# Row tiles made of two 64-row blocks, and a new order of stages, in a two-layer sparse graph attention kernel

**Trace summary.** One profiled execution on the slowest core, in us unless ns is written; L12 is line 12 of the kernel. 1 busy time (PEld: TensorE's weight loads), 2 busy tenths in 40 slices (PEclk: granted clock), 3 DMA queues, 4 the chain that ended last, 5 costly groups with the idle time before them and its releaser, 6 DMA issues. The chain is left out here.

```text
span 438.8 us, 5476 instructions
## 1 busy us (share of the span) xinstructions
PE 253.4 (58%) x1394; PEld 177.0 (40%) x1394; DVE 306.4 (70%) x865; ACT 166.4 (38%) x473; POOL 214.7 (49%) x327
## 2 busy tenths in 40 slices
PE   0408776756766386759848887705108514486580
PEld 0306553434534264447636664403006312264350
DVE  2996999989799589997996786932125513748682
ACT  5422645530483247624522544100100312627544
POOL 7275446637416673722478411477725773164100
PEclk9999969665866589857967998557557855686796
DMA  8969366617736833610174400244422542142201
GB/s 300 353 150 360 140 194 225 224 56 234 244 108 186 294 104 122 177 45 25 53 197 110 133 2 26 65 114 113 108 59 70 131 112 68 49 116 70 67 25 54
DMA packets 24517, 57.95 MB, mean 132 GB/s; under 512 B 6592, under 2 KB 14912, under 8 KB 22432
## 3 DMA queue, kind: packets, MB, share of 16 engines
q0 software_dynamic: 10032, 31.77, 26.4%
q1 hardware_dynamic: 14448, 25.77, 16.7%
HBM read 53.20 MB, written 4.33 MB: 131 GB/s over the span
## 5 line engine op out<-in xcount | busy, mean ns | idle before, releaser
L1051 POOL DMA_INDIRECT e_ring<-table,e_col_i x78 | 74.6, 956 | 55.7 <-PE e_pl L1399 24.2
L1051 POOL DMA_INDIRECT e_ring<-in_kv,e_col_i x78 | 78.9, 1011 | 43.1 <-issue 22.7
L1425 PE MATMUL e_po<-e_weighted,e_sel_edges 128*128 128x264 f32 x158 | 48.0, 457 | 14.3 <-DVE e_weighted L1699 14.2
L1406 PE MATMUL e_po<-e_mean_row,e_diagonal 128*128 128x264 f32 x64 | 25.8, 497 | 40.0 <-issue 24.0
L1469 DVE RECIPROCAL e_rden<-e_po 128x8 f32<-128x8 f32 x32 | 6.6, 206 | 57.4 <-remote 42.7
L1425 PEld LDWEIGHTS e_po<-e_weighted,e_sel_edges 128*128 128x128 f32 x158 | 34.7, 229 | 24.0 <-DVE e_weighted L1699 17.3
L1501 DVE MAX8 e_raw<-e_search 128x8 bf16<-128x256 bf16 (+1 forms) x88 | 41.6, 515 | 1.2
L1371 PE MATMUL e_pq<-e_left,e_sel_rows 128*128 128x256 bf16 x156 | 39.6, 351 | 0.0
L1699 DVE TENSOR_TENSOR e_weighted<-e_ring,e_pc 128x528 f32<-128x528 f32 (+1 forms) x42 | 27.1, 681 | 12.6 <-remote 5.1
L1144 ACT ACTIVATE e_search<-e_search 128x2048 bf16<-128x2048 int32 x16 | 30.6, 1912 | 13.4 <-DVE e_raw L1501 5.5
L1406 PEld LDWEIGHTS e_po<-e_mean_row,e_diagonal 128*128 128x128 f32 x64 | 12.5, 230 | 47.1 <-issue 46.1
(11 more groups left out here) (221 smaller groups left out, 604.9 us busy)
## 6 DMA issues: line engine op xcount, KB each, us to landing
e_search<-in_adj SPq DMA_DIRECT2D x16, 1024.0 KB
table<-e_hx SPq DMA_DIRECT2D x16, 136.0 KB
e_ring<-in_kv SPq DMA_DIRECT2D x1, 2112.0 KB, 13.2
out<-e_prod SPq DMA_DIRECT2D x16, 128.0 KB
e_ring<-in_kv,e_col_i POOLq DMA_INDIRECT x78, 4.0
e_ring<-table,e_col_i POOLq DMA_INDIRECT x78
e_xres<-in_x SPq DMA_DIRECT2D x2, 512.0 KB, 9.5
e_xres<-in_x SPq DMA_DIRECT2D x3, 256.0 KB, 9.6
```

The costliest lines, as they stand in the source:

```text
L1051: nc.gpsimd.indirect_dma_start(out=rings[layer][:, q % RING[layer], :], out_offset=None, in_=kv if layer == 0 else table, in_offset=bass.I ...
L1406: nc.tensor.matmul(po[n % 2][:, 0:CV], diagonal[:, n % 3, :], mean_row[:], start=True, stop=False)
L1425: last = nc.tensor.matmul(po[n % 2][:, 0:CV], selection(layer, q, 1)[:, 0, :], weighted[plan.weighed_into(b)][:, j * CV:(j + 1) * CV], sta ...
```

**Old kernel.**

| what | value |
|---|---|
| time, median of 3 runs | 438.35 us (434.06 to 442.06) |
| profiled execution, its own time | 440.06 us |
| its span | 438.8 us |
| DVE busy | 306.4 us (70%), 865 instructions |
| PE busy | 253.4 us (58%) |
| POOL busy | 214.7 us (49%), 327 instructions |
| ACT (ScalarE) busy | 166.4 us (38%) |
| mean granted clock of PE | 0.758 |

**Computes.**

```python
def _L0_gnn_ref(x1, x2, v, adj):
    q = x1.reshape(n, 8, -1).transpose(1, 0, 2) * SCALE      # k from x2, vv from v likewise
    scores = jnp.where(adj > 0, jnp.einsum('hnd,hmd->hnm', q, k), NEG_FILL)
    out = jnp.einsum('hnm,hmd->hnd', jax.nn.softmax(scores, axis=-1), vv)
    return out.transpose(1, 0, 2).reshape(n, -1)
def _L1_gnn_ref(x, adj, W_w, W_b, a):
    h = (x @ W_w.T + W_b).reshape(Bn, H, D)
    e = jax.nn.leaky_relu(s_src[:, None, :] + s_dst[None, :, :], negative_slope=0.2)
    e = jnp.where(adj[:, :, None] == 0, jnp.float32(-1000000000.0), e)
    attn = jax.nn.softmax(e, axis=1)
    return jax.nn.elu(jnp.einsum('ijh,jhd->ihd', attn, h).reshape(Bn, H * D))
x = _layernorm(x + _L0_gnn_ref(x, L0_gnn_x2, L0_gnn_v, adj))
x = _layernorm(x + _L1_gnn_ref(x, adj, L1_gnn_W_w, L1_gnn_W_b, L1_gnn_a))
```

**Change tried.** Rows are dealt to tiles as pairs of 64-row blocks, a dense block with a less dense one; chunks, runs of the search, groups and kept candidates are set anew for these tiles (75 chunks instead of 78, 13 in the big tile instead of 16). Loads of adj, loads of x, stores of the table and stores of the output become two transfers of 64 rows each; x of the groups from the third on is loaded from within the list of stages. The rank of a stage is lowered by 0.2 times the length of the chain of stages that follows from it. The distances that `select` compares (`far`) are bf16 instead of f32. The mean of V no longer waits for the weights, which now come behind it. Times in the model of the order are adjusted in many places; most of these lines are left out here.

```diff
+BLOCK = 64
+TILES = ((0, 12), (1, 6), (2, 5), (3, 30), (4, 13), (7, 8), (9, 14), (10, 11), (15, 27), (16, 26), (17, 23), (18, 24), (19, 22), (20, 31), (21, 25), (28, 29))
-CHUNKS = (16, 8, 6, 5, 5, 4, 4, 4, 4, 4, 3, 3, 3, 3, 3, 3)
-SEGS = (16,) + (8,) * 7 + (4,) * 8
+CHUNKS = (13, 8, 7, 5, 5, 5, 4, 4, 3, 3, 3, 3, 3, 3, 3, 3)
+SEGS = (16, 16, 8, 8) + (4,) * 8 + (2, 2, 4, 2)
-GROUPS = ((1,), (0,), (10, 11, 12, 13), (6, 7, 8, 9), (4, 5), (2, 3), (14, 15))
-KEEP = (24, 0, 16, 16, 24, 24, 16)
+GROUPS = ((2,), (0,), (8, 9, 10, 11), (6, 7, 12, 13), (3, 4, 5), (1,), (14, 15))
+KEEP = (24, 0, 16, 16, 24, 32, 16)
+FORESIGHT = 0.2
...
+    def chains(self, followers):
+        open_ends = {stage: len(followers.get(stage, [])) for stage in self.stages}
+        done = [stage for stage, n in open_ends.items() if n == 0]
+        chain = {}
+        for stage in done:
+            engine, time, _, after, lag, _, _ = self.stages[stage]
+            chain[stage] = time + max((chain[f] + (0.0 if self.stages[f][0] == engine else lag) for f in followers.get(stage, [])), default=0.0)
+            for a in after:
+                open_ends[a] -= 1
+                if open_ends[a] == 0:
+                    done.append(a)
+        return chain
...
+        chain = self.chains(followers)
+        ranks = {stage: rank - FORESIGHT * chain[stage] for stage, (_, _, rank, *_) in self.stages.items()}
...
-            stage = min((st for st in able[engine] if earliest(st) <= begin), key=lambda st: self.stages[st][2])
+            stage = min((st for st in able[engine] if earliest(st) <= begin), key=ranks.get)
...
-            put("DVE", 0.115 * m + 0.05, rank, ("select", k, i, c, m), ("far", k, i, c, m))
+            put("DVE", 0.04 * m + 0.06, rank, ("select", k, i, c, m), ("far", k, i, c, m))
...
-    put("PE", 2.2, 0.0, ("sum_w",), ("w",))
+    put("PE", 2.2, 0.0, ("sum_w",), ("w",), ("copy_mean", 0))
...
-        put("PE", 2.6, 0.0, ("mean_v", j), ("v",), ("copy_w",))
+        put("PE", 3.9 if j < 3 else 2.6, 0.0, ("mean_v", j), ("v",))
...
-        far = search_flat[:, 3 * N:4 * N].rearrange("p (i n) -> p i n", i=2)
+        far = search_flat[:, 3 * N:4 * N].bitcast(BF16).rearrange("p (i n) -> p i n", i=2)
...
-                sp.dma_start(adj_tile[:, k % 2, :], adj[t * P:(t + 1) * P, :]).then_inc(adj_loaded[k % 2], 16)
+                for i in range(1 if k < 2 else 2):
+                    sp.dma_start(adj_tile[half_of(i), k % 2, :], adj[rows_of(t, i), :]).then_inc(adj_loaded[k % 2], 16)
...
-                sp.dma_start(xres[:, k0:k0 + n, :], x[t0 * P:(t0 + n) * P, :].rearrange("(t p) c -> p t c", p=P)).then_inc(x_loaded[g], 16)
+                for j, t in enumerate(GROUPS[g]):
+                    for i in range(2):
+                        sp.dma_start(xres[half_of(i), plan.k0[g] + j, :], x[rows_of(t, i), :]).then_inc(x_loaded[g], 16)
...
-            for g in range(2, NG):
-                load_x(g)
             for stage in stages:
...
+                elif stage[0] == "x" and stage[1] >= 2:
+                    load_x(stage[1])
...
-                    sp.dma_start(table[t * P:(t + 1) * P, :], hx[:, k % 2, :]).then_inc(table_stored[k % 2], 16)
+                    for i in range(2):
+                        sp.dma_start(table[rows_of(t, i), :], hx[half_of(i), k % 2, :]).then_inc(table_stored[k % 2], 16)
...
-                    sp.dma_start(out[t * P:(t + 1) * P, :], y_out[:, k % 2, :]).then_inc(out_stored[k % 2], 16)
+                    for i in range(2):
+                        sp.dma_start(out[rows_of(t, i), :], y_out[half_of(i), k % 2, :]).then_inc(out_stored[k % 2], 16)
...
             own = Steps(act, s("act_step"))
+            for k in range(2):
+                act.dma_start(adj_tile[half_of(1), k, :], adj[rows_of(plan.order[k], 1), :]).then_inc(adj_loaded[k], 16)
...
                 elif stage[0] == "sum_w":
-                    pe.wait_ge(s("const_ready"), N_CONST)
+                    pe.wait_ge(s("mean_ready"), 1)
...
                     if j == 0:
-                        pe.wait_ge(s("w_ready"), 3)
+                        pe.wait_ge(s("const_ready"), N_CONST)
                         pe.wait_ge(s("v_loaded"), 16)
```

More of the change, by code:

```diff
@@ L174, in found_by @@
             return g + (q - self.q0[g]) // 4 + 1
-        return g + 1 + (3 if g > BIG_GROUP else 0)
+        return g + 1 + ((self.C[BIG_GROUP] - 1) // 4 if g > BIG_GROUP else 0)
     def ended_in(self, layer, g, i):
@@ L252, in listed @@
         g = plan.group_of_q(q)
-        return ("find_big", (q - plan.q0[g]) // 4 * 4 + 3) if g == BIG_GROUP else ("find", g)
+        return ("find_big", min((q - plan.q0[g]) // 4 * 4 + 3, plan.C[g] - 1)) if g == BIG_GROUP else ("find", g)
     def turned(layer, q):
@@ L276, in list_stages @@
             for p in range(parts_of[k]):
-                time = (3.0 if big else 0.8 if parts_of[k] == 4 else 1.35) + (1.3 if p == 0 else 0.0) + ((1.1 if KEEP[g] == 16 else 1.7) if p == parts_of[k] - 1 else 0.0)
+                time = (3.35 if big else 0.8 if parts_of[k] == 4 else 1.3) + (1.25 if p == 0 else 0.0) + (2.5 if big else (0.45 * (KEEP[g] // TOP)) if p == parts_of[k] - 1 else 0.0)
                 kept_free = g and not big and p == parts_of[k] - 1
@@ L282, in list_stages @@
         put("PE", 0.5, rank, ("prefix", g), ("sign", k0 + n - 1), listed(plan.q0[g] - 1) if g else None)
-        put("DVE", 0.6, rank, ("place", g), ("prefix", g), ("count", g))
-        put("DVE", 0.35 if g == BIG_GROUP else 0.7, rank, ("pack", g), ("place", g), last_rows(k0 + n - 1))
+        put("DVE", 0.5, rank, ("place", g), ("prefix", g), ("count", g))
+        put("DVE", 0.35 if g == BIG_GROUP else 0.6, rank, ("pack", g), ("place", g), last_rows(k0 + n - 1))
         if g != BIG_GROUP:
@@ L299, in list_stages @@
                 put("ACT", 0.65, rank, ("copy_big", c), ("move_big", c), ("find_big", c - 2) if c >= 2 else None)
-                put("DVE", 0.65, rank, ("find_big", c), ("copy_big", c))
+                put("DVE", 0.62, rank, ("find_big", c), ("copy_big", c))
     def gather_stages(layer, g):
@@ L320, in edge_stages @@
             for i, (c0, m) in enumerate(plan.batches[0, g]):
-                put("PE", 0.42 * m, rank, ("queries", g, i), ("left_2", g), ("move", g), scored(b0 + i - 2) if b0 + i >= 2 else None)
+                put("PE", 0.36 * m, rank, ("queries", g, i), ("left_2", g), ("move", g), scored(b0 + i - 2) if b0 + i >= 2 else None)
             for i in range(0, nb, 2):
@@ L324, in edge_stages @@
                 c = some[-1][0] + some[-1][1]
-                put("DVE", 0.67 * sum(m for _, m in some) + 0.1, rank, ("score", 0, g, i), ("queries", g, i + len(some) - 1), ("gather", 0, plan.q0[g] + c - 1),
+                put("DVE", 0.62 * sum(m for _, m in some) + 0.05, rank, ("score", 0, g, i), ("queries", g, i + len(some) - 1), ("gather", 0, plan.q0[g] + c - 1),
                     ("turn", 0, g - 2) if g >= 2 else None)
@@ L328, in edge_stages @@
         else:
-            put("DVE", 0.65, early, ("score", 1, g), ("copy_src", g), ("gather", 1, (plan.q0[g] + plan.C[g] - 1) | 1), ("turn",) + divmod(n - 2, NG))
+            put("DVE", 0.65, early, ("score", 1, g), ("copy_src", g), ("gather", 1, min((plan.q0[g] + plan.C[g] - 1) | 1, NQ - 1)), ("turn",) + divmod(n - 2, NG))
             scores = ("score", 1, g)
@@ L336, in edge_stages @@
         put("PE", 0.7, early, ("turn", layer, g), scores, one_before and ("weigh",) + where[one_before - 1], listed(NQ - 1) if n == NG - 1 else None)
-        put("DVE", 2.2 if g == BIG_GROUP else 1.5, early, ("scan", layer, g), ("turn", layer, g), last_pens("copy_pens", g), ("exp",) + divmod(n - 1, NG) if n else None)
+        put("DVE", 2.0 if g == BIG_GROUP else 1.4, early, ("scan", layer, g), ("turn", layer, g), last_pens("copy_pens", g), ("exp",) + divmod(n - 1, NG) if n else None)
         put("ACT", 0.35, early, ("exp", layer, g), ("scan", layer, g), ("back",) + divmod(n - 1, NG) if n else None)
@@ L342, in edge_stages @@
             had = plan.place_before(b)
-            put("DVE", 0.36 * m, rank - 0.1, ("weigh", layer, g, i), ("back", layer, g), ("sums",) + where[plan.reporting(had)] if had is not None else None)
+            put("DVE", 0.34 * m, rank - 0.1, ("weigh", layer, g, i), ("back", layer, g), ("sums",) + where[plan.reporting(had)] if had is not None else None)
             firsts = [plan.k0[g] + j for j, t in enumerate(GROUPS[g]) if c0 <= plan.c_first[t] < c0 + m]
@@ L379, in all_stages @@
     put("SP", 0.0, 0.0, ("v",), lag=18.0)
-    put("SP", 0.0, 0.0, ("w",), lag=30.0)
-    put("PE", 2.2, 0.0, ("sum_w",), ("w",))
+    put("SP", 0.0, 0.0, ("w",), lag=34.0)
+    put("PE", 2.2, 0.0, ("sum_w",), ("w",), ("copy_mean", 0))
     put("ACT", 0.7, 0.0, ("copy_w",), ("sum_w",))
@@ L395, in all_stages @@
     for g in range(NG):
-        put("PE", 0.12 * plan.C[g] + 0.2, g + 2, ("turn_src", g), ("spread", g), holds="pt")
```

(41 more changed lines are left out.)

9 lines of the change are left out of this document (3 added, 6 removed).

**After the run.** The kernel now needs 3.1% more time.

The changed kernel takes 450.94 us (median of 10 runs, 448.52 to 451.71) against 438.03 us before (10 runs): a ratio of 1.0314 [1.0272, 1.0356]. The ratio, with its 95% interval in brackets, is of fast runs alone; by that count the execution that was profiled before (440.06 us) is a slow one, so differences between the two profiles come out smaller than those between the times. The changed kernel is 12.9 us slower, where 12 us faster was forecast. The profiled execution took 452.1 us, its span is 450.5 us.

The account below looks back on a forecast made before the run. It took VectorE to bound list building and layer 0 up to about 250 us, and gathers layer 1 from about 280 us. Sum: 438.4 - 8 - 4 + 1 = 427 us; predicted 426 us, range 411 to 440.

Parts of the forecast that it names:

- The step that failed: SyncE's queue: doubled transfers cost issue time there, which is not the limit; 1 us counted against the gain.
- the early loads of x: Start of the kernel: early x loads no longer share the DMA with the first adj tiles; no size of its own.
- The new ranks: Order of stages: they work mostly in a stretch already full of work, so they were given nothing.
- The strongest rival: Layer 1: a stage waiting for gather or softmax goes ahead of ready work; about 447 us; slower at all 0.13.
- VectorE work saved in all: Layer 0: 11 us less VectorE work, counted as 8 us because VectorE also waits there.
- the selections with bf16 input: Layer 0, VectorE: half of some 9 us of f32 selections over 78 chunks goes, 4 to 5 us.
- three chunks fewer: Layer 0, VectorE: weighing at 0.35 us each, plus scores and the big tile's search, saves 4 to 5 us together.
- fewer runs of the search: Layer 0, VectorE: search runs regrouped over several tiles, together some 2 us less.
- layer 1, three gathers fewer: Layer 1, GpSimd: three gathers go, about 1.3 us each with issue between; 4 us less, earliest in its first two groups.

**Why the prediction was wrong.**

**The main cause, shown.** The changed kernel is 12.9 us slower mainly because the loads of x for the later groups, now 28 transfers of 64 rows where there were five larger ones, are issued on SyncE's queue ahead of the fifth tile of adj. They hold the queue for 18.34 us, where the five held it for 3.98. With 10.4 us that the queue had lost ahead of them, that tile is asked for at 58.85 us instead of 34.04; ScalarE waits 16.64 us for it, and VectorE, which bounds this part of the kernel, waits 14.4 us for ScalarE's work behind it. VectorE is busy 24.32 of the 50 us from 25 to 75 us, where it was busy 43.45. With nothing changed but the place of these loads in the queue, behind the tiles of adj, the kernel took 438.79 us instead of 450.94, and VectorE was busy 36.66 of these 50 us. The rows of x are wanted later: in that kernel GpSimd first read them at 71.60 us, and the first 8 loads had gone out from 42.20 us on. The list of stages did not see this. Any stage of SyncE that could start was put on its queue, which the model of the order takes to be idle then, and the loads of x could always start; the loads of the weights count for no time in that model, and in the trace they held the queue until 40.47 us.

The step that failed is the one that said that the doubled transfers cost issue time on SyncE's queue, "which is not the limit", and that counted 1 us for it, from no row. It is not the queue's time in all that bounds the kernel, but the queue runs in order, and one tile of adj, on which ScalarE and then VectorE depend, stood behind 28 loads that nobody waited for yet. The term was 12 us, not 1 (with all 18.34 us of these loads moved out of the way; by 14.4 us they had grown). Two things could have been read before: these loads were not doubled, since each of the five had fetched a whole group, and the trace before has them at 30.02 us, right ahead of the fifth tile at 34.04. The prediction took the early loads of x to share the DMA with the first tiles of adj and their move for a small gain; but in the order of the queue they did not move.

**The new ranks were given nothing; they cost about 4 us.** The prediction counted no time for them, as they would work in a stretch that is full of work already. With the share of the chain of stages in the ranks set to 0 the kernel took 446.78 us instead of 450.94, and with the loads of x behind the tiles of adj as well 434.63 instead of 438.79; 446.78 and 434.63 are from four runs each, the latter on another chip, so the 4 us hold to some 2 us. In the trace the first gather of layer 0 starts at 36.9 us with chains and at 25.2 without, and layer 1 lasts 164.0 and 160.2 us. One part can be followed: with chains TensorE waits 9.13 us for the weights ahead of sums of the second group, and VectorE waits 8.3 us for these; without chains the sums stand ahead of the weights, as they did before. How much of the 4 us is this, and how much lies in layer 1, is not shown; only the sum of the ranks' effects is.

**The strongest rival was named and came true in part.** It said that the order would make one more wait for the softmax in layer 1 and gave about 447 us. The long waits of the gathers for softmax weights were three with 30.6 us in all before, and are four with 40.2 us after. The measured 450.94 us is near its 447, but by another way: with the loads of x behind the tiles of adj there are still four such pauses (10.0, 9.1, 10.8 and 10.0 us), layer 1 still takes 163.2 us, and the kernel is no slower than before, so they are not the main cause.

**What is left of the change gains less than was counted.** Without the two costs (the loads of x behind the tiles of adj, and no chain in the ranks) the kernel takes 434.63 us against 440.31 us before in the same comparison, 5.7 us less (ratio 0.9863 [0.9787, 0.9939]); the sum had counted 12 us of gain, 11 after its 1 us of cost, which makes 427 us; the forecast of 426 us gives no reason for the last one. The terms, each with what it measured:

| term | forecast | measured |
|---|---|---|
| VectorE work saved in all | 11 us, 8 of them in time | 7.8 us of busy time |
| of it, the selections with bf16 input | 4 to 5 us | nothing: 8.62 us before, 8.75 after; 6.21 without the two costs |
| of it, three chunks fewer (weighing, scores, the big tile's search) | 4 to 5 us | 4.6 us |
| of it, fewer runs of the search | 2 us | 1.6 us |
| layer 1, three gathers fewer | 4 us less | 4.7 us more; 1.1 us more without the two costs |
| doubled transfers on SyncE's queue | 1 us | 12.1 us |
| new ranks | 0 | 4.2 us |

For the three chunks the prediction's figures, three times 3 x 0.35 us, make 3.2 us and not 4 to 5; the 4.6 us measured lie in both layers.

A selection did become quicker, though by a quarter to a third and not by half: groups of VectorE after (count, busy us, mean ns, idle before) and, last, one in the kernel without the two costs. Before, 1024 columns took 752 ns and 384 took 427.

```profile
L1597 DVE TENSOR_SCALAR e_sel_rows<-e_search,e_half 128x512 bf16<-128x512 bf16 x2 | 3.5, 1748 | 0.0
...
L1597 DVE TENSOR_SCALAR e_sel_rows<-e_search,e_half 128x384 bf16<-128x384 bf16 x8 | 2.3, 316 | 0.1
...
L1597 DVE TENSOR_SCALAR e_sel_rows<-e_search,e_half 128x1024 bf16<-128x1024 bf16 x2 | 1.0, 482 | 0.0
...
L1598 DVE TENSOR_SCALAR e_sel_rows<-e_search,e_half 128x512 bf16<-128x512 bf16 x2 | 0.7, 351 | 0.0
```

The sum of all selections stayed where it was because of the two of 512 columns, which took 1748 ns on average where the 1024 columns took 482. The timeline after shows what ran beside them:

```profile
131.64 2.05 DVE L1597 TENSOR_SCALAR e_sel_rows<-e_search,e_half 128x512 bf16<-128x512 bf16 x1
131.66 1.89 POOL L1094 TENSOR_TENSOR e_left<-e_xres 128x1024 f32<-128x1024 f32 x1
...
133.63 1.90 POOL L1099 TENSOR_TENSOR e_left<-e_left 128x1024 f32<-128x1024 f32 x1
134.23 1.44 DVE L1597 TENSOR_SCALAR e_sel_rows<-e_search,e_half 128x512 bf16<-128x512 bf16 x1
```

Each of the two runs beside a subtraction of GpSimd over 1024 columns and ends about 0.15 us after it. With the loads of x behind and the chains kept the same pairing is there, with 2.05 and 1.44 us again; with the share of the chain at 0 no such subtraction runs beside them, and they take 0.35 us each. So the new order, not the bf16 input, kept this gain away.

In layer 1, three gathers of 0.956 us are gone, 2.9 us of busy time. In the kernel without the two costs the long waits of the gathers for softmax weights grew from 30.6 us to 35.5 us, and the layer takes 160.3 us instead of 159.2 (one profile each). Work taken off the gathers is given back to the waits between them, so the count of gathers is not what bounds this layer alone.

The start is slower too: the sign of the second tile, ScalarE's first pass over it, begins at 12.9 us instead of 8.3, with two transfers to each tile. This is in every variant that was run with 64-row transfers. Packets of adj took 0.349 us each on average before, 0.583 after, and the share of the DMA engines' time that SyncE's queue took rose from 16.7% for 25.77 MB to 23.5% for 24.72 MB. It is not that more of them are under way at once: where no packet of another kind was under way, there were about 16 packets of adj at a time in both traces, and one took 0.36 us on average before (median 0.309) and 0.54 us after (median 0.561). So the transfers of 64 rows are themselves slower here. Why, and what it costs the kernel, is open: the one run that was to tell fetched each tile by one transfer that took 20 to 25 us, and it tells nothing on this.

A lower granted clock of TensorE is not the main cause. From 25 to 75 us the clock was 0.64 of full speed after, so for most of the time at the lower of its two levels (1.2 and 2.4 GHz), while TensorE was busy 16.92 of the 50 us; before it was 0.93 with 32.66 us busy. With the loads of x behind the tiles of adj, it was still 0.61 there, and the 12 us were gone.

**What to carry to other kernels.**

A transfer costs two things: the bytes, and its place in a queue that issues in order. When a change cuts transfers into more or moves them, count them, read the issuing engine's own timeline and ask, for each of them, which load stands behind it and who waits for that one; a load that is wanted late should be given a rank that says so, even when the queue is idle. And a count of work saved is worth its time only in stages where nothing else ends last: here some 7 us of VectorE's work and three gathers came to 5.7 us, and that only once the loads of x stood behind the tiles of adj and the chains were out of the ranks.

**What was not expected of the hardware.**

- A load of 64 rows and 64 KB held SyncE's queue for 0.65 us (18.34 us for 28), not much less than one of the loads of 256 or 512 KB before, 0.80 us (3.98 us for 5): what the loads of x took of the queue went by their number and hardly by their size. The Trainium skill, page "DMA: Bandwidth & Descriptors", section "Issuing engines are not separate DMA queues", calls the sequencer's time to start a DMA usually small beside the DMA itself; here it was 0.65 us beside 2.4 us from issue to landing, and 28 of them in a row decided the result.
- A transfer of 1 MB whose source had two blocks as its outer dimension took 20 to 25 us.
- A selection of 512 bf16 columns on VectorE took 2.05 and 1.44 us beside a subtraction of GpSimd, and 0.35 us without one beside it.
- Some waits end long after the instruction that the result came from. In layer 1 after, ScalarE's copy of turned source scores begins at 310.66 us, after 20.40 us of idle time that the trace puts down to something it cannot name, while TensorE's turns had ended at 293.8 us. Before, VectorE had 42.7 us of such waits in 5 places. What released them is open.

```profile
310.66 0.25 ACT L1232 COPY e_src<-e_pt 128x112 f32<-128x112 f32 x1 [20.40 <-remote]
```
